# Up-projections as plain fp32 on 64-row tiles, feed-forward chunks taken in twos

## The edit

The up-projections read `XN` itself. Each image is one plain fp32 product with 64 rows: rows 0 to 63 of the weights and of `XN` for image 0, rows 64 to 127 for image 1, into two different banks. The split of the activations and of the weights, its buffers and its semaphores go. In the feed-forward the two images of one half of the hidden units now stand side by side in the order, chunks are taken in twos (up(k), up(k+1), down(k-1), down(k)), and `hid` has 12 tiles. The expert stage keeps its order of groups.

```diff
-        hid = sb("hid", [P, 8, CW])
-
-        xs = sb("xs", [P, 2, 2, CW], F32R)
-        w1p = sb("w1p", [P, 2 + LAYERS, 2, FF], F32R)
-        w1e = sb("w1e", [P, 2, EXP * P], F32R)
+        hid = sb("hid", [P, 12, CW])
+
+        w1p = sb("w1p", [P, 2 + LAYERS, FF])
+        w1e = sb("w1e", [P, EXP * P])
...
-            split_weights(dve, n, bb[:, 0:FF])
+            dve.tensor_copy(w1p[:, n, :], bb[:, 0:FF]).then_inc(s_w1, 1)
...
                 def up(k):
                     if k == 0:
-                        pe.wait_ge(s_w1l, it + 1)
-                    pe.wait_ge(s_lo, done(1, k))
-                    for u in range(4):
-                        n = 4 * k + u
-                        if n >= len(UP_BANKS):
-                            pe.wait_ge(s_ge, done(4, n - len(UP_BANKS)))
-                        elif n == shared:
+                        pe.wait_ge(s_w1, it + 1)
+                    pe.wait_ge(s_xn, norms * CH + k + 1)
+                    for j in range(2):
+                        n = 4 * k + 2 * j
+                        if n + 1 >= len(UP_BANKS):
+                            pe.wait_ge(s_ge, done(4, n + 1 - len(UP_BANKS)))
+                        elif n <= shared <= n + 1:
                             pe.wait_ge(s_rs, norms * CH + CH)
-                        h, j = divmod(u, 2)
-                        exact(pe, up_bank(n)[:, 0:width], w1p[:, it, 0, j * P:(j + 1) * P],
-                              w1p[:, it, 1, j * P:(j + 1) * P], xs[:, k % 2, h, 0:width]).then_inc(s_up, 1)
+                        for h in range(2):
+                            r = slice(h * C, (h + 1) * C)
+                            pe.matmul(up_bank(n + h)[:, 0:width], w1p[r, it, j * P:(j + 1) * P],
+                                      XN[r, k * width:(k + 1) * width], start=True, stop=True).then_inc(s_up, 1)
...
-                for k in range(CH):
+                up(0)
+                for k in range(1, CH, 2):
                     up(k)
-                    if k:
-                        down(k - 1)
-                down(CH - 1)
+                    if k + 1 < CH:
+                        up(k + 1)
+                    down(k - 1)
+                    down(k)
...
-                        if k >= 2 and u == 0:
-                            act.wait_ge(s_dn, done(1, k - 2))
-                        act.activation(hid[:, 4 * (k % 2) + u, 0:width], up_bank(4 * k + u)[:, 0:width], ACT.Gelu,
-                                       bias=f1[:, u % 2:u % 2 + 1]).then_inc(s_ge, 1)
+                        if k >= 3 and u == 0:
+                            act.wait_ge(s_dn, done(1, k - 3))
+                        act.activation(hid[:, 4 * (k % 3) + u, 0:width], up_bank(4 * k + u)[:, 0:width], ACT.Gelu,
+                                       bias=f1[:, u // 2:u // 2 + 1]).then_inc(s_ge, 1)
...
                 for k in range(CH + 1):
-                    if 1 <= k < CH - 1:
-                        if k == 1:
-                            dve.wait_ge(s_xn, norms * CH + CH)
-                        split_chunk(dve, it, k + 1, width, lambda: used(k + 1))
...
@@ experts, TensorE
-                            pe.wait_ge(s_lo, (2 + LAYERS) * CH + k + 1)
+                            pe.wait_ge(s_xn, (7 + 2 * LAYERS) * CH + k + 1)
                         if i == 2:
                             pe.wait_ge(s_rs, 16 * CH)
-                        if i >= 4:
-                            pe.wait_ge(sm["gelu"], i - 3)
-                        exact(pe, banks[UP[i % 4]][:, 0:CW], w1e[:, 0, e * P:(e + 1) * P],
-                              w1e[:, 1, e * P:(e + 1) * P], xs[:, k % 2, h, :]).then_inc(sm["up"], 1)
+                        if h == 0 and i >= 4:
+                            pe.wait_ge(sm["gelu"], i - 2)
+                        r = slice(h * C, (h + 1) * C)
+                        pe.matmul(banks[UP[i % 4]][:, 0:CW], w1e[r, e * P:(e + 1) * P], XN[r, k * CW:(k + 1) * CW],
+                                  start=True, stop=True).then_inc(sm["up"], 1)
...
@@ experts, VectorE
-                        if m == 0:
-                            split_chunk(dve, 2 + LAYERS, 1, CW, lambda: None)
-                        if e == 2 and 1 <= k < CH - 1:
-                            split_chunk(dve, 2 + LAYERS, k + 1, CW, lambda: dve.wait_ge(sm["up"], U * k))
```

More of the change, by code:

```diff
@@ L285, in _ @@
                     pool.wait_ge(s_xn, done(CH - 1))
[L287 to L319, removed]
+        s_w1 = sem("w1_stored")
         s_fg = sem("fold_matrices")
@@ L351, in fold_products @@
                 pe.wait_ge(s_fb, PAIR_FREE[n])
-                pe.wait_ge(s_w1l, PAIR_FREE[n])
+                pe.wait_ge(s_w1, PAIR_FREE[n])
             pe.wait_ge(s_fg, 2 * n + 1)
@@ L369, in fold_stored, with fold_w1 @@
             act.activation(w[:, TW["p"]:TW["p"] + out_cols], ba[:, 3 * P:3 * P + out_cols], ACT.Copy).then_inc(s_fs, 1)
-        def fold_split(dve, n, w, out_v):
+        def fold_w1(dve, n, w, out_v):
             bb = banks[PAIRS[n] + 1]
@@ L382, in vit_tower @@
         s_fr = sem("ff_residual")
[L384 to L393, removed]
         def feed_forward(block, it, width, cols, w2, f1, f2, norms, after=None, shared=1):
@@ L432, in down @@
                             last = pe.matmul(banks[4 + k % 2][h * C:(h + 1) * C, 0:width],
-                                             w2[:, j * C:(j + 1) * C], hid[:, 4 * (k % 2) + 2 * h + j, 0:width],
+                                             w2[:, j * C:(j + 1) * C], hid[:, 4 * (k % 3) + 2 * j + h, 0:width],
                                              start=(j == 0), stop=(j == 1))
                     last.then_inc(s_dn, 1)
-                for k in range(CH):
+                up(0)
+                for k in range(1, CH, 2):
                     up(k)
-                    if k:
-                        down(k - 1)
-                down(CH - 1)
+                    if k + 1 < CH:
+                        up(k + 1)
+                    down(k - 1)
+                    down(k)
             @block.scalar
@@ L447, in _ @@
                         act.wait_ge(s_up, done(4, 4 * k + u))
-                        if k >= 2 and u == 0:
-                            act.wait_ge(s_dn, done(1, k - 2))
-                        act.activation(hid[:, 4 * (k % 2) + u, 0:width], up_bank(4 * k + u)[:, 0:width], ACT.Gelu,
-                                       bias=f1[:, u % 2:u % 2 + 1]).then_inc(s_ge, 1)
+                        if k >= 3 and u == 0:
+                            act.wait_ge(s_dn, done(1, k - 3))
+                        act.activation(hid[:, 4 * (k % 3) + u, 0:width], up_bank(4 * k + u)[:, 0:width], ACT.Gelu,
+                                       bias=f1[:, u // 2:u // 2 + 1]).then_inc(s_ge, 1)
             @block.vector
             def _(dve):
-                def used(k):
-                    if k >= 2:
-                        dve.wait_ge(s_up, done(4, 4 * (k - 2) + 3))
                 for k in range(CH + 1):
-                    if 1 <= k < CH - 1:
-                        if k == 1:
-                            dve.wait_ge(s_xn, norms * CH + CH)
-                        split_chunk(dve, it, k + 1, width, lambda: used(k + 1))
                     if k:
@@ L640, in split_fold @@
                         n = (k - 3) // 2
-                        fold_split(dve, n, tw[:, n, :], tv[:, n, TV["p"]:TV["p"] + 2])
+                        fold_w1(dve, n, tw[:, n, :], tv[:, n, TV["p"]:TV["p"] + 2])
                     if k >= 5:
@@ L714, in _ @@
                         pe.wait_ge(s_fb, 2)
-                        pe.wait_ge(s_w1l, 2)
+                        pe.wait_ge(s_w1, 2)
                         pe.wait_ge(s_id, 3 * 16)
@@ L996, in vit_tower @@
                            lambda k, r: [(strip(k), xcols(base + k * STRIP, STRIP), r)],
-                           ready=strip_added, early=early_splits(it, STRIP, norms + 1), dve_squares=LN2_DVE,
+                           ready=strip_added, dve_squares=LN2_DVE,
                            squares_given=True, act_given=LN2_ACT, variances_given=len(LN2_DVE),
@@ L1017, in fold_matrices_and_split @@
                     w, v, out_w, out_v = lin_fold(k // 2 - 1)
-                    fold_split(dve, 1 + k // 2, w, out_v)
+                    fold_w1(dve, 1 + k // 2, w, out_v)
             def fold_products_of(pe, k):
@@ L1042, in _ @@
             def _(dve):
-                fold_split(dve, 2 + LAYERS - 1, lw[:, LAYERS - 1, :], lv[:, LAYERS - 1, LV["o"]:LV["o"] + 2])
+                fold_w1(dve, 2 + LAYERS - 1, lw[:, LAYERS - 1, :], lv[:, LAYERS - 1, LV["o"]:LV["o"] + 2])
             @block.gpsimd
@@ L1106, in _ @@
                         if k == 0:
-                            pe.wait_ge(s_w1l, 2 + LAYERS + min(it, 2))
+                            pe.wait_ge(s_w1, 2 + LAYERS + min(it, 2))
                             pe.wait_ge(s_fs, 2 + LAYERS)
@@ L1386, in moe_stored @@
                     w = slice(part * HALF_UP, (part + 1) * HALF_UP)
```

(5 more changed lines are left out.)

## The computation

```python
# windowed blocks, twice (64 -> 256 -> 64)
y = _layernorm(x, p['n2g'], p['n2b'])
y = jax.nn.gelu(y @ p['w1'].T + p['b1'], approximate=False)
x = x + y @ p['w2'].T + p['b2']
...
# linear-attention layers, four times (64 -> 256 -> 64)
h = _ln(x, g2[l], b2[l])
x = x + jax.nn.gelu(h @ W1[l] + bf1[l], approximate=False) @ W2[l] + bf2[l]
...
# experts, all eight evaluated (64 -> 128 -> 64)
for e in range(E):
    h = jax.nn.gelu(jnp.einsum('bsd,dh->bsh', xn, W1[e]) + b1[e], approximate=False)
    y_e = jnp.einsum('bsh,hd->bsd', h, W2[e]) + b2[e]
    y = y + y_e * w_full[..., e, None]
```

## The kernel as it stood

| | before |
|---|---|
| time, median of 3 | 930.97 us (929.98 to 931.65) |
| profiled execution | 931.15 us, span of its slowest core 929.1 us |
| TensorE matmul busy | 850.8 us, 92% |
| TensorE weight load busy | 527.9 us, 57% |
| VectorE busy | 680.6 us, 73% |
| ScalarE busy | 596.6 us, 64% |
| GpSimd busy | 387.3 us, 42% |
| chain that ended last | PE 69%, DVE 18%, ACT 5%, issue 3%, POOL 3% |
| granted TensorE clock, mean by core | 0.976 to 0.980 |

### Profiler output for the unedited kernel

The page is one execution under the profiler, slowest core; times in us unless marked ns, Lnnn a source line. Parts: engine busy times, 40 slices in busy tenths (PEclk is TensorE's granted clock), DMA queues, the critical chain, the costliest instruction groups (busy, mean ns, idle before and its releaser), DMA issues.

```text
span 929.1 us, 20237 instructions; the slowest of 8 cores (924.9 to 929.1 us)
## 1 busy us (share of the span) xinstructions
PE 850.8 (92%) x7587; PEld 527.9 (57%) x7587; DVE 680.6 (73%) x1259; ACT 596.6 (64%) x1188; POOL 387.3 (42%) x464
## 2 busy tenths in 40 slices
PE   6989999989899999889899988989998998789995
PEld 3446666645466666555575575557556654555562
DVE  4558888888588888886678759667966887485562
ACT  1465766676666666666677677667676667456562
POOL 2077787830778788403060043006003400155664
PEclk9989999999999999999999999999999999799998
DMA  3240000000000000000000000000000000355662
GB/s 76 27 155 2 2 2 2 2 2 1 1 3 2 2 3 2 2 0 22 26 2 1 1 1 1 1 1 2 1 1 1 1 1 1 65 125 102 127 159 64
DMA packets 28181, 23.08 MB, mean 25 GB/s; under 512 B 18021, under 2 KB 26853, under 8 KB 27926
## 3 DMA queue, kind: packets, MB, share of 16 engines
q1 hardware_dynamic: 27694, 21.70, 10.4%
q10 hardware_dynamic: 392, 0.09, 0.0%
HBM read 19.82 MB, written 1.81 MB: 23 GB/s over the span
## 4 chain that ended last, share of the span: by engine, by line
PE 69%; DVE 18%; ACT 5%; issue 3%; POOL 3%; DMA 0%; POOLq 0%; DVEq 0%; ACTq 0%; SPq 0%
PE bank L733 10%; PE bank L432 7%; PE bank L309 6%; PE bank L741 5%; PE bank L310 5%; PE bank L229 4%; PE bank L797 4%; PE bank L1638 4%; DVE XN L269 3%; PE bank L1201 3%; PE bank L1115 2%; PE bank L1212 2%; PE bank L780 2%; PE bank L802 2%; PE bank L1190 2%
## 5 line engine op out<-in xcount | busy, mean ns | idle before, releaser
L928 POOL TENSOR_TENSOR ssb<-ssb,smax 128x392 f32<-128x392 f32 x128 | 107.8, 842 | 56.3 <-DVE smax L887 56.3
L816 ACT ACTIVATE prob<-ssb 128x392 f32<-128x392 f32 x128 | 69.0, 539 | 93.9 <-POOL ssb L928 91.8
L733 PE MATMUL bank<-kbd,qbd 128*128 128x392 f32 x256 | 120.0, 554 | 3.0 <-issue 3.0
L923 POOL TENSOR_TENSOR kbd<-ksb,headmask 128x392 f32<-128x392 f32 x128 | 108.3, 847 | 0.9 <-ACT ksb L857 0.9
L248 ACT ACTIVATE rs<-bank,rows 128x396 f32<-128x396 f32 (+1 forms) x128 | 74.2, 590 | 53.0 <-PE bank L229 49.7
L229 PE MATMUL bank<-KS,spread 128*128 128x396 f32 (+1 forms) x240 | 99.1, 538 | 8.0 <-ACT KS L242 2.8
L1292 POOL TENSOR_TENSOR qs<-raw,qm 99x512 f32<-99x512 f32 x16 | 17.2, 1075 | 213.5 <-DVE qm L1262 213.5
L901 DVE RECIPROCAL rcp<-bank 128x196 f32<-128x196 f32 x64 | 88.3, 1380 | 17.6 <-PE bank L802 17.1
L741 PEld LDWEIGHTS bank<-ident,prob 128*128 128x128 f32 x512 | 63.4, 141 | 40.9 <-issue 23.0
L1696 ACT ACTIVATE hid<-bank,mv 128x396 f32<-128x396 f32 x128 | 65.4, 593 | 33.1 <-PE bank L310 32.6
L450 ACT ACTIVATE hid<-bank,lv 128x396 f32<-128x396 f32 x128 | 64.6, 595 | 28.5 <-PE bank L310 28.4
(11 more groups left out here) (222 smaller groups left out, 1860.6 us busy)
## 6 DMA issues: line engine op xcount, KB each, us to landing
KS<-moe_weights SPq DMA_DIRECT2D x128, 99.0 KB, 3.5
lw<-in_lin_w SPq DMA_DIRECT2D x4, 512.0 KB, 10.2
pos<-in_positions SPq DMA_DIRECT2D x1, 1584.0 KB, 10.3
out<-raw SPq DMA_DIRECT2D x14, 99.0 KB
tw<-in_tok_w SPq DMA_DIRECT2D x2, 512.0 KB, 4.8
rel<-in_rpb_rev SPq DMA_DIRECT2D x49, 3.1 KB, 2.5
mw<-in_moe_w SPq DMA_DIRECT2D x1, 520.0 KB
w1f<-in_moe_w SPq DMA_DIRECT2D x1, 512.0 KB
```

What stands on the lines that cost most here:

```text
L733: pe.matmul(banks[1 + i % 2][:, 0:HEADS * WIN], qbd[:, (i // NW) % 2, i % NW, :], kbd[:, i % 4, :, :], start=True, stop=True).then_inc(sa[ ...
L923: pool.tensor_tensor(kbd[:, g % 4, :, :], k.unsqueeze(1).broadcast_to([P, HEADS, WIN]), headmask[:, :].unsqueeze(2).broadcast_to([P, HEADS ...
L928: pool.tensor_tensor(ssb[:, i % 3, :, :], ssb[:, i % 3, :, :], smax[:, i % 3, :].unsqueeze(2).broadcast_to([P, HEADS, WIN]), ALU.subtract) ...
```

## Forecast, written ahead of the run

TensorE was taken to set the pace in the feed-forward blocks. Their 48 chunks were to give 17 us, block starts to cost 3 and the experts to give 5: 19 us less, 912 us, range 899 to 925.

## Timing with the edit

Run time went down by 1.8%.

| | before | changed |
|---|---|---|
| time, median | 930.48 us (929.59 to 931.65, 4 runs) | 914.5 us (912.46 to 915.31, 4 runs) |
| ratio to before | | 0.9824, 95% interval 0.9804 to 0.9844 |
| span of each core, profiled run | 924.9 to 929.1 us | 905.4 to 912.4 us |
| granted TensorE clock, by core | 0.976 to 0.980 | 0.976 to 0.984 |

The kernel is 1.8% faster, 16.0 us by the medians. The granted clock is the same within a per cent, so the gain is not one of clock. Each median takes in every execution of its kernel; two of them, one of the kernel before (951.8 us) and one of the kernel with the splits kept (1050.51 us), had a lower granted clock, and the ratios leave them out.

A forecast was written before the change was run, and what follows sets the result against it.

The forecast's parts named there:

- TensorE sets the pace in a feed-forward block: Feed-forward, first linear layer: TensorE has a period of 3.13 us a chunk, 1.65 up and 1.48 down; gelu fits inside.
- The splits taken off VectorE ahead of the block save little: Start of a feed-forward block: variance products and gelu table load still hold up ScalarE, so removing the splits gains little.
- Two 64-row fp32 products run side by side: Up-projections: if a pair's two row tiles overlap, eight fp32 records need 1.37 us.
- products one after the other: Rival, up-projections: row tiles do not overlap, up takes 2.74 us instead of 1.65, total about 1015 us; chance of slower 0.11.
- Shorter up phase, 1.65 to about 1.37 us: Feed-forward chunks: up falls from 1.65 to about 1.37 us, so up plus down takes about 2.85 us.
- Fewer changes of shape, 0.1 us a chunk: Feed-forward: taking chunks in twos halves the array's shape changes, an estimated 0.1 us a chunk more saved.
- The start costs 0.5 us a block because the banks fill while the gelu table loads: Start of a feed-forward block: first six up tiles fill their banks during the table load, costing 0.5 us, 3 us total.
- The expert stage gives 5 us: Expert stage, order unchanged: perhaps 0.15 us less a group, 5 us over 32 groups, part lost to accumulation on GpSimd.

## Afterwards

### Why the time came out within the range, and why the sum was wrong

The kernel went from 930.48 to 914.5 us, against 912 us predicted with a range of 899 to 925. The main cause is that the fp32 products let the splits on VectorE go, which had held TensorE back at the start of each feed-forward block: with the new products but the splits kept, the kernel took 925.89 us, and without the splits, in the old order of chunks and with 12 gelu tiles, 916.24. That is 9.7 of the 16 us. The new products by themselves brought 5.5 us, and the order in twos the last 1.7 us, which is within the uncertainty of those times.

- **TensorE sets the pace in a feed-forward block: right in the steady part only.** Before, a chunk there took 3.13 us with up- and down-projections back to back. For the first three chunks VectorE set it: the second and third up-projections waited 1.24 and 0.49 us for a split, each split taking 1.9 us between the normalisations.
- **The splits taken off VectorE ahead of the block save little: this step failed.** The prediction looked at the first up-projection, held by the variance products and ScalarE, which indeed moved only 0.3 us. It did not follow the chain to the third, which starts 12.34 us after the first variance product with the splits and 10.99 without. This block gets 1.35 us shorter by it and the six blocks together 9.6 us, all of the 9.7 within the noise. (The kernel without the splits also had 12 gelu tiles for 8, but by its trace eight would not have held up a gelu call in the block of the first linear layer.)
- **Two 64-row fp32 products run side by side: right.** Eight records take 1.53 us, against the 2.74 us that the prediction gave for products one after the other. When the feed-forward issued both products of one image before those of the other, an up phase of one chunk still took 1.54 us, so the overlap does not hang on alternation. A phase of two chunks went from 2.96 to 3.80 us and the kernel to 929.05 us, and the trace shows where: in the second chunk the first product of image 1 waited for a gelu call to free its bank, and its weights loaded 0.05 us after that call, while image 0 ran alone at 0.33 us a record. The Trainium skill, "TensorEngine Tiling (Array Packing)", Key Properties, says that different tiles execute in parallel; the trace agrees, with 0.18 us a record here against 0.34 for a full-array fp32 record.
- **Shorter up phase, 1.65 to about 1.37 us: mis-sized.** It measured 1.53 us. The term left out the time at a change of shape, 0.10 us if estimated as twice one chunk's phase (1.53 us) less the phase of two (2.96 us). The sum also has a slip: 3.13 less 2.85 is 0.28, with the 0.1 for the order 0.38 us a chunk, where it went on with 0.35, 1 us too little over 48 chunks. And the chunks ahead of the third gained nothing by it: with the products alone the third up-projection started at 501.42 us of the trace, before at 501.36, and the block gained 0.5 us instead of 8 x 0.12 = 1.0.
- **Fewer changes of shape, 0.1 us a chunk: right for the steady part, and mostly given back.** A pair of chunks takes 5.77 us in twos and 2 x 3.01 singly, 0.125 us a chunk. But the first down-projection now stands behind a third up-projection that waits for gelu calls, so a block takes 30.22 us instead of 30.58, 0.4 us and not 1. In six blocks that is 2.2 us, against 1.7 by the times. The Trainium skill, "TensorEngine Tiling (Array Packing)", Key Properties, states that a change of tiling mode drains TensorE; that two phases of one chunk take 0.10 us (up) and 0.15 us (down) longer than one of two agrees.
- **The start costs 0.5 us a block because the banks fill while the gelu table loads: this step failed too.** The banks do fill, and TensorE then waited 0.87 us for a gelu call. But before it had waited 1.24 and 0.49 us for splits in the same place. From the first variance product to the fourth up-projection it is 14.15 us now (483.06 to 497.21) and was 15.47 (489.03 to 504.50): 1.3 us less a block instead of 0.5 more.
- **The expert stage gives 5 us: too much.** It gave 2.1 us over the cores' medians (134.4 to 132.2 us), 2.0 of them already with the products alone (132.4). A group went from 3.12 to 3.01 us where TensorE sets the pace; in its first half the stage waits for other things. One instance: in the slowest core of the changed kernel VectorE waited 5.40 us for the spread weights to land, and TensorE then 2.37 us:

```profile
834.80 1.20 DVE L1666 SCALAR_TENSOR_TENSOR pos<-bank,mv,KS 128x396 f32<-128x396 f32 x2 [5.40 <-DMA KS<-moe_weights]
...
835.58 2.91 PE L1587 MATMUL bank<-hid,mw 128*64 128x396 f32 x8 [2.37 <-DVE pos L1666]
```

So the number came out near because errors cancelled: 17 us were put down to shorter phases and fewer changes of shape in 48 chunks, which by the runs gave about 5 us (3.0 us by the products ahead of the experts, and 1.7 us by the order), 5 us to the experts, which gave 2, a loss of 3 us to the start of the blocks, and almost nothing to the work taken off VectorE, which gave most.

### What to carry to other kernels

Before the steady period of a loop is multiplied by the number of turns, look at the first turns, where another engine may set the pace: six blocks of eight chunks had three chunks each at VectorE's pace. A product with 64 rows of contraction can be issued as two row tiles side by side, and then plain fp32 takes no longer than a split into fp32r parts with twice the products, without the split. The two need not be neighbours in the order, but neither half should wait for a bank while the other works alone: with both products of one image issued first, which by the trace led to such waits, the kernel took 14.6 us more. An order that is free in one form can cost dearly in another: chunks in twos gained some 2 us at most without the splits, and with them the kernel rose from 925.89 to 974.75 us.

### What was not expected of the hardware

With both products of image 0 (rows 0 to 63) issued ahead of both of image 1 (rows 64 to 127), products of the two halves still ran side by side: eight records took 1.54 us, where one after the other, at the 0.33 us of a record that ran alone, they would take 2.7 (an estimate, 8 x 0.33). And the casts of a split were slower in the expert stage, where GpSimd adds up at the same time: 11 of its 14 took 634 ns or more, and none of the 98 casts ahead of it over 367. In the kernel before, one cast took 361 ns by the median of all and 1,182 at most:

```profile
L298 DVE CAST xs<-XN x112: 345/361/1182, 204.6 to 896.1; 64x396 fp32r<-64x396 f32 x80, 64x392 fp32r<-64x392 f32 x32
```

The slow ones stand beside GpSimd's additions of 1.03 us in the timeline. Whether one holds up the other is not shown: no run here isolates it.
